# Gathering the first expert slot with one-hot matmuls, and adding the residual of two images on VectorE

## The edit

The rows of slot 0 are gathered without DRAM. For each tile VectorE compares the places with 0 to 127, which gives a one-hot matrix, and TensorE adds `hot.T @ rows` of the nine tiles into one PSUM bank; ScalarE copies it into `xs`. The scatter stays for all tiles, and slots 1 to 7 and the further ones are loaded as before, from the next load on. Row numbers become floats with an offset. `fill_slots` moves behind the norm of slot 0, the turn of slot 1 behind the second turn of slot 0, and six of seven warming matmuls ahead of the slots go. Apart from this, the residual of images 0 and 1 is added by VectorE, no longer by a matmul.

```diff
+ADDED = 2
-NO_ROW = 1 << 20
+NO_ROW = 2 * REG
@@ sync
-            for s in range(E):
-                after_slots(sp, xs_in, s, 16)
+            for s in range(1, E):
+                after_slots(sp, xs_in, s - 1, 16)
@@ tensor: project, and the new gather
-                        last = mm(dst[0:m, i * CE:(i + 1) * CE], lhs, wproj_sb[:, g, :], False, (i, g) == (n - 1, G - 1))
+                        last = mm(dst[0:m, i * CE:(i + 1) * CE], lhs, wproj_sb[:, g, :], b < ADDED and g == 0,
+                                  g == G - 1 and (b < ADDED or i == n - 1))
+            def first_rows(b):
+                t0, n = routed_tiles(b)
+                pe.wait_ge(hot_ready, b + 1)
...
+                for t in range(t0, t0 + n):
+                    m = P if t < CLS else B
+                    last = mm(FIRST_ROWS[:, 0:ROW], hot[0:m, t, :], rows[0:m, t, :], t == 0, t == CLS)
+                if b + 1 == B:
+                    last.then_inc(first_mm, 1)
@@
-                if kind == "pj":
+                if kind == "pj" and n >= ADDED:
                     first_residual(n, SPARE[kind, n])
@@
-            keep_warm(1, bank[4][:, :])
             rank(2, SPARE["rk", 2])
+            first_rows(0)
+            first_rows(1)
+            first_rows(2)
             keep_warm(1, bank[4][:, :])
             rank(3, SPARE["rk", 3])
+            first_rows(3)
             count(0, SPARE["cn", 0])
-            keep_warm(7, bank[4][:, :])
+            keep_warm(1, bank[4][:, :])
@@
             slot_turn(0)
-            for s in range(E):
+            slot_up(0)
+            slot_turn_hidden(0)
+            slot_turn(1)
+            for s in range(1, E):
                 slot_up(s)
                 slot_turn(s + 1)
-                if s:
-                    slot_down(s - 1)
+                slot_down(s - 1)
@@ scalar
-                    "pj": lambda b, _: keep_rows(b)}
...
+            act.wait_ge(first_mm, 1)
+            copy(xs[:, 0:ROW], FIRST_ROWS[:, 0:ROW]).then_inc(first_in, 1)
             slot_turned(0)
-            for s in range(E + 1):
+            slot_gate(0)
+            slot_turned_hidden(0)
+            slot_turned(1)
+            for s in range(1, E + 1):
@@ vector: second_residual, the one-hot matrices, the order
+                if b < ADDED:
+                    dve.wait_ge(h1x_ready, 1 + t + n)
+                    dve.tensor_tensor(rows[:, t:t + n, 0:C], out[:, :, 0:C], h1[:, t:t + n, :], ALU.add)\
+                       .then_inc(rows_read, 1)
+                    dve.tensor_tensor(h2_x[:, t:t + n, :], out[:, :, C:CE], h1_x[:, t:t + n, :], ALU.add)\
+                       .then_inc(rows_ready, 1)
...
+            def find_first(b):
+                t, n = routed_tiles(b)
+                dve.wait_ge(pos_ready, b + 1)
+                dve.tensor_tensor(hot[:, t:t + n, :], pos_i[:, t:t + n].unsqueeze(2).broadcast_to([P, n, P]),
+                                  spot[:, :].unsqueeze(1).broadcast_to([P, n, P]), ALU.is_equal).then_inc(hot_ready, 1)
...
             place_rows(2, SPARE["rk", 2])
             keep_probs(2)
+            find_first(2)
             choose(3, None)
             place_rows(3, SPARE["rk", 3])
             keep_probs(3)
-            fill_slots(0, SPARE["cn", 0])
+            find_first(3)
...
             slot_norm(0)
-            for s in range(E + 1):
+            fill_slots(0, SPARE["cn", 0])
+            slot_hidden(0)
+            slot_norm(1)
+            for s in range(1, E + 1):
```

More of the change, by code:

```diff
@@ L238, in build @@
         h1, h1_x = hx[:, :, 0:C], hx[:, :, C:CE]
-        rows_i = rows[:, :, :].bitcast(I32)
         stat2 = sb("stat2", [P, LATE, 6])
@@ L258, in build @@
         xs, at = carve(0, P, SLOTS * ROW)
-        xs_i = xs[:, :].bitcast(I32)
         xn3, at = carve(at, P, 2 * P)
@@ L268, in build @@
         y, at = carve(at, P, 2, C)
-        y_row = sb("y_row", [P, 2], U32)
+        y_row = sb("y_row", [P, 2], I32)
+        row_id = sb("row_id", [P, TILES], I32)
         nt, at = carve(at, 1, E * NJ + 6 * E + MORE)
@@ L275, in build @@
         wle, at = carve(at, 1, SEGS * E)
+        spot, at = carve(at, P, P)
+        spot_i, at = carve(at, P, P)
+        hot, at = carve(at, P, TILES, P)
+        spot_i = spot_i.bitcast(I32)
         idx_in, lwt_in, wft_in, k_in, int2_in, small_in, wqkv_in, attn_w_in, rout_w_in = (
@@ L321, in build @@
         grids_in, dve_done, h1_ready = (sem(n) for n in ("grids_in", "dve_done", "h1_ready"))
+        ids_made, hot_ready, first_mm, first_in = (sem(n) for n in ("ids_made", "hot_ready", "first_mm", "first_in"))
         block = ctx.enter_context(nc.Block())
@@ L370, in build @@
         SPARE["cn", 0] = SPARE["rk", 1]
+        FIRST_ROWS = VALUES[GROUPS - 2]
         PEXP = [HALVES * (b + 1) for b in range(B - 1)] + [TILES]
@@ L534, in _ @@
                 gather(px0[:, g, :], pix0, COL0 + g, px0_in if g < GATHERED - 2 else px0_last_in)
-            pool.iota(rows_i[:, 0:CLS, C + 3], [[S, B], [P, HALVES]], base=1,
-                      channel_multiplier=1).then_inc(row_ids, 1)
-            pool.iota(rows_i[0:B, CLS, C + 3:C + 4], [[0, 1]], base=0, channel_multiplier=S).then_inc(row_ids, 1)
+            pool.iota(row_id[:, 0:CLS], [[S, B], [P, HALVES]], base=1 - NO_ROW, channel_multiplier=1).then_inc(ids_made, 1)
+            pool.iota(row_id[:, CLS:TILES], [[0, 1]], base=-NO_ROW, channel_multiplier=S).then_inc(ids_made, 1)
             for b in range(B):
@@ L556, in _ @@
             pool.drain()
+            pool.iota(spot_i[:, :], [[1, P]], base=0, channel_multiplier=0).then_inc(ids_made, 1)
             pool.wait_ge(wvx_ev, 1)
@@ L623, in slot_out @@
                 pool.wait_ge(y_ready, s + 1)
-                pool.indirect_dma_start(out=out, out_offset=bass.IndirectOffsetOnAxis(ap=y_row[:, i:i + 1], axis=0),
+                pool.indirect_dma_start(out=out, out_offset=bass.IndirectOffsetOnAxis(ap=y_row[:, i:i + 1].bitcast(U32), axis=0),
                                         in_=y[:, i, :], in_offset=None, bounds_check=last_row,
@@ L918, in rank @@
                 last.then_inc(rank_mm, 1)
+            def first_rows(b):
+                t0, n = routed_tiles(b)
+                pe.wait_ge(hot_ready, b + 1)
+                pe.wait_ge(prob_ready, b + 1)
+                pe.wait_ge(rstd2_ready, b + 1)
+                pe.wait_ge(rows_ready, b + 1 if b + 1 < B else B + 1)
+                pe.wait_ge(row_ids, 2)
+                for t in range(t0, t0 + n):
[3 more added lines that the diff above has]
+                    last.then_inc(first_mm, 1)
             def count(_, dst):
@@ L1190, in keep_rows @@
                      SPARE["pj", b][0:m, 0:n * CE].rearrange("p (i c) -> p i c", i=n)[:, :, 0:C]).then_inc(rows_ready, 1)
-            work = {"xt": rows_turned, "v": values_made, "q": queries, "k": keys, "cs": class_exps, "rk": route_exps,
-                    "pj": lambda b, _: keep_rows(b)}
+            work = {"xt": rows_turned, "v": values_made, "q": queries, "k": keys, "cs": class_exps, "rk": route_exps}
             def tasks(plan):
@@ L1281, in _ @@
             then(dve.memset(wv_pad[:, :, :, D:HP], 0.0))
-            then(dve.memset(empty[:, :, :], 0.0))
-            dve.memset(empty[:, :, C + 3:C + 4].bitcast(I32), NO_ROW).then_inc(empty_ready, 1)
+            dve.memset(empty[:, :, :], 0.0).then_inc(empty_ready, 1)
             then(dve.memset(factor[:, N:S], 1.0))
@@ L1459, in second_residual @@
                 out = src[0:m, 0:n * CE].rearrange("p (i c) -> p i c", i=n)
[L1460 to L1465, removed]
+                if b < ADDED:
[4 more added lines that the diff above has]
+                       .then_inc(rows_ready, 1)
+                    dve.wait_ge(rows_read, b + 1)
+                    for i in range(n):
+                        last = dve.bn_stats(stat2[0:m, i, :], rows[:, t + i, 0:C])
+                    then(last)
+                else:
+                    for i in range(n):
+                        last = dve.bn_stats(stat2[0:m, i, :], out[:, i, 0:C])
+                    done[0] += 1
+                    last.then_inc(dve_done, 1)
+                    dve.tensor_copy(h2_x[0:m, t:t + n, :], out[:, :, C:CE]).then_inc(rows_read, 1)
+                    dve.wait_ge(dve_done, done[0])
                 for i in range(n):
@@ L1552, in place_with_probs @@
                 keep_probs(b)
+                dve.wait_ge(ids_made, 3)
+                then(dve.tensor_copy(spot[:, :], spot_i[:, :]))
+                find_first(b)
+                dve.tensor_copy(rows[:, 0:CLS, C + 3], row_id[:, 0:CLS]).then_inc(row_ids, 1)
+                dve.tensor_copy(rows[0:B, CLS, C + 3:C + 4], row_id[0:B, CLS:TILES]).then_inc(row_ids, 1)
             work = {"nt": queries_over, "cs": class_max, "ct": class_turned,
@@ L1580, in _ @@
             finish_group(GROUPS - 2)
+            find_first(1)
             finish_group(GROUPS - 1)
@@ L1590, in _ @@
             keep_probs(3)
-            fill_slots(0, SPARE["cn", 0])
```

(9 more changed lines are left out.)

## The program it belongs to

```python
h = tok_ref(x, W0, b0, W1, b1, W2, b2, Wf, bf, idx0, idx1, idx2)
h = concatenate([broadcast_to(cls_tok), h], axis=1)          # (4, 257, 192)
h = h + attn_ref(layernorm(h), w_qkv, w_proj, b_proj)
h = h + ffn_ref(layernorm(h), router_w, router_b, w1, w2, w3)

def ffn_ref(hidden_states, router_w, router_b, w1, w2, w3):
    x = hidden_states.reshape(-1, 192)
    route = softmax(x @ router_w + router_b)
    max_prob, max_ind = max(route), argmax(route)
    for e in range(8):
        xe = where(max_ind == e, x, 0.0)
        oe = silu(xe @ w1[e]) * (xe @ w2[e]) @ w3[e]
        out = out + where(max_ind == e, oe, 0.0)
    return out.astype(bfloat16) * max_prob
```

## Where the time went without the edit

| what | value |
|---|---|
| median of 3 runs | 190.85 us |
| time of the profiled execution | 192.85 us |
| its span | 190.9 us |
| mean granted TensorE clock | 0.977 |
| PE / DVE / ACT / POOL busy | 176.3 / 102.2 / 68.7 / 52.7 us |

### Profiler output for the unedited kernel

One profiled execution on the slowest core, in us unless ns is written; L12 is line 12 of the kernel. 1 busy time (PEld: TensorE's weight loads), 2 busy tenths in 40 slices (PEclk: granted clock), 3 DMA queues, 4 the chain that ended last, 5 costly groups with the idle time before them and its releaser, 6 DMA issues.

```text
span 190.9 us, 3487 instructions
## 1 busy us (share of the span) xinstructions
PE 176.3 (92%) x1204; PEld 118.0 (62%) x1204; DVE 102.2 (54%) x337; ACT 68.7 (36%) x189; POOL 52.7 (28%) x80
## 2 busy tenths in 40 slices
PE   6999999898979999999999999798899999999950
PEld 3989888597656856666666655333366666665430
DVE  6869344377565475664987867752233333333320
ACT  2130014315435645334473741610344333333420
POOL 6877774022120101101212141550001220322222
PEclk9999799999999999999999999969999999999998
DMA  5971000089999999999201000011212999100000
GB/s 186 274 196 15 5 7 4 0 249 260 255 270 258 201 298 413 407 412 402 107 5 42 0 24 21 26 64 42 63 44 61 333 362 356 45 24 21 20 19 17
DMA packets 18095, 27.71 MB, mean 145 GB/s; under 512 B 2251, under 2 KB 14141, under 8 KB 18074
## 3 DMA queue, kind: packets, MB, share of 16 engines
q1 hardware_dynamic: 16258, 24.68, 42.4%
q0 software_dynamic: 1632, 2.07, 3.8%
q10 hardware_dynamic: 184, 0.69, 1.0%
HBM read 18.51 MB, written 9.11 MB: 145 GB/s over the span
## 4 chain that ended last, share of the span: by engine, by line
issue 27%; PE 18%; POOLq 8%; DVE 3%; POOL 2%
PE psum L641 17%; POOLq L622 7%; POOL routed_rows L565 1%; POOL rows L515 1%; POOLq L616 1%; POOL out L624 1%; PE psum L826 1%; DVE nmax L1424 0%; DVE stat L1461 0%; POOLq L402 0%; DVE topi L1489 0%; DVE logits L1479 0%; DVE turn L1450 0%; DVE factor L1452 0%; PE psum L816 0%
## 5 line engine op out<-in xcount | busy, mean ns | idle before, releaser
L1424 DVE TENSOR_REDUCE nmax<-psum 128x2 f32<-128x512 f32 x32 | 20.4, 686 | 9.3 <-PE psum L641 9.3
L641 PE MATMUL psum<-wup_sb,area 64*128 64x512 f32 (+1 forms) x64 | 24.3, 629 | 0.6 <-ACT area L1076 0.6
L624 POOL DMA_INDIRECT out<-area,y_row x10 | 9.9, 990 | 50.9 <-DVE area L1618 32.5
L509 POOL DMA_INDIRECT area<-pix,idx_sb x22 | 21.3, 966 | 7.3 <-issue 6.0
L1159 ACT ACTIVATE area<-psum 128x512 f32<-128x512 f32 x32 | 17.1, 598 | 14.3 <-PE psum L641 14.3
L641 PE MATMUL psum<-heads,wqk_sb 96*128 96x257 f32 (+1 forms) x80 | 19.5, 371 | 0.7 <-ACT heads L1076 0.5
L1076 ACT ACTIVATE area<-psum 128x256 f32<-128x256 f32 (+5 forms) x26 | 12.8, 494 | 19.6 <-PE psum L988 12.4
L641 PE MATMUL psum<-heads 32*128 32x256 f32 x256 | 18.5, 399 | 0.9 <-DVE nmax L1424 0.7
L641 PE MATMUL psum<-w_sb,wup_sb 128*128 128x192 f32 x80 | 18.9, 393 | 0.0
L1609 DVE TENSOR_TENSOR area<-area,psum 128x512 f32<-128x512 f32 x10 | 6.9, 688 | 21.4 <-ACT area L1239 15.7
L641 PEld LDWEIGHTS psum<-heads,wqk_sb 96*128 96x128 f32 x80 | 12.9, 189 | 6.1 <-issue 4.0
(11 more groups left out here) (182 smaller groups left out, 274.8 us busy)
## 6 DMA issues: line engine op xcount, KB each, us to landing
routed_rows<-empty SPq DMA_DIRECT2D x8, 882.0 KB, 13.5
wup_sb<-wup SPq DMA_DIRECT2D x8, 768.0 KB, 14.2
w_sb<-w SPq DMA_DIRECT2D x8, 384.0 KB, 16.0
heads<-wup SPq DMA_DIRECT2D x4, 768.0 KB, 5.2
heads<-w SPq DMA_DIRECT2D x4, 384.0 KB, 6.4
area<-routed_rows SPq DMA_DIRECT2D x8, 98.0 KB, 1.9
k<-consts ACTq DMA_DIRECT2D x1, 660.5 KB, 4.2
wqk_sb<-wqk SPq DMA_DIRECT2D x1, 384.0 KB, 5.6
```

What stands on the lines that cost most here:

```text
L509: pool.indirect_dma_start(out=dst, out_offset=None, in_=src, in_offset=bass.IndirectOffsetOnAxis(ap=idx_sb[:, col:col + 1].bitcast(U32), a ...
L624: pool.indirect_dma_start(out=out, out_offset=bass.IndirectOffsetOnAxis(ap=y_row[:, i:i + 1], axis=0), in_=y[:, i, :], in_offset=None, bou ...
L641: return pe.matmul(dst, lhs, rhs, start=first, stop=last)
L1424: dve.tensor_reduce(nmax[:, head // HG % 2, :, head % HG], S_BANK[head][:, :].rearrange("p (i n) -> p i n", i=HALVES), AX_X, ALU.max, nega ...
```

## On the chip

New time over old: 0.983, so faster.

The kernel after took 188.14 us (median of 10 runs, 186.71 to 189.42) against 191.95 us for the kernel before beside it (10 runs, 190.34 to 193.68). The ratio is 0.983, with a 95% interval of 0.977 to 0.989: faster by 1.7%, about 3.3 us. It is the ratio of the means of fast runs alone, so the three of the kernel before that took over 193.2 us do not count in it, and it shows a little less than the 3.8 us between the medians. The profiled execution took 186.08 us, with a span of 183.9 us.

The account below looks back on a forecast made before the run. Slot 1's start, held by slot 0's DRAM trip, was taken to set the end: 190.85 - 3.4 - 1.0 = 186.5 us at full clock, 188 to 189 at low clock, about equally likely; forecast 187.3 us (185.3 to 189.6).

Parts of the forecast that it names:

- Slot 0's norm 4.6 us earlier: After routing: with slot 0 off the DRAM trip, its norm starts near 126.4 us, not 131.04, 4.6 us earlier.
- The four terms: From last places to slot 0's norm: compare 0.5 us, gathering matmuls 1.1, ScalarE copy 0.35, delay of last rank 0.4.
- Slot 1's up matmuls 3.4 us earlier: At slot 1's start: its up matmuls, following slot 0's product, start near 133.9 us, not 137.27, saving 3.4 us.
- no longer binds by much: Slot 1's rows still come through DRAM, at about 131 us, while slot 0's hidden product ends near 131.9.
- The residual 1.0 us: In attention: two identity matmuls of 0.7 to 0.9 us each leave full TensorE, VectorE adds instead; 1.0 us saved.
- the low clock in slot 0: Slot 0's turn and up matmuls partly at the lower clock: 188 to 189 us in all, about equally likely as full clock.
- a full clock: The case without a clock dip in slot 0: 186.5 us in all, about equally likely as the low clock.
- at the lower of the two levels for part of them they cost 1.5 to 2.5 us more: Slot 0's turn and up matmuls, lying where the clock was 0.77 before, take 1.5 to 2.5 us longer.

## Afterwards

### Why the prediction was right, and where it was not

**The main cause.** The kernel after is 1.7% faster because the first slot of the experts no longer waits for its rows to go out to DRAM and come back. In the kernel before, slot 0's norm came 8.36 us after the last expert choice, and VectorE idled 3.94 us for the load; with the gather by one-hot matmuls it came after 3.77 us. With the gather taken out of the new kernel again, the load of slot 0 and seven warming matmuls (matmuls that compute nothing and keep TensorE busy) put back, and all else kept, the norm came after 8.31 us, VectorE idled 7.16 us, and the kernel took 192.94 us, 1% more than before. Of the 3.9 us that the two traces differ by after the start of attention, 3.3 lie between the last expert choice and slot 1's up matmuls, and 0.6 are the residual's.

**Slot 0's norm 4.6 us earlier: measured 4.59, with errors that cancel.** The prediction added up a compare of 0.5 us, gathering matmuls of 1.1, a copy of 0.35 and 0.4 of delay of the last rank. They measured 0.56, 1.46, 0.33 and 0.2. The matmuls were undersized: those of the last image and the class rows took 1.46 us for six instructions, 0.24 us each, where the row that the estimate went by has eight in 1.47 us, 0.18 each. The delay of the rank was oversized by 0.2 us. The four terms make 2.35 us from the last place at 123.34, that is 125.7 us, and the norm was put at 126.4: 0.7 us of the forecast have no term. They measured 0.55, most of it the 0.43 us between the start of the last place and the start of the compare, in which VectorE turns counts into `pos_i`.

**Slot 1's up matmuls 3.4 us earlier: right, 3.32.** The rest of slot 0's gain went where the prediction put it: 1.27 us are lost because slot 1's norm, turn and copy follow slot 0's product. Putting the old order of these steps back, with the gather kept, brought the up matmuls 0.82 us forward. The prediction also held that slot 1's own trip through DRAM "no longer binds by much". That was so, but nothing is to spare: with one more load ahead of slot 1's, its up matmuls came 0.87 us later.

How long such a trip takes, the trace of the kernel before shows: from the start of the last scatter, which GpSimd issues (127.12 us), to SyncE's issue of slot 0's load (129.08) it took 1.96 us, and from there to the norm (131.04) again 1.96. The Trainium skill (DMA: Bandwidth & Descriptors, "Anatomy of one DMA") puts a fixed cost of about 2.0 us on each transfer issued by GpSimd, most of it the receipt of the write, which is heaviest for HBM. The 1.96 us of the scatter agree with the size; what they consist of no trace here shows.

**The residual 1.0 us: the mechanism was right, the size was not.** The stretch of attention in which TensorE lost two identity matmuls became 0.61 us shorter (72.88 to 72.27), and with the residual back on TensorE it was 72.89. The prediction had 0.7 to 0.9 us for each of the two matmuls and counted 1.0 us in all, since VectorE takes on the adds; it was still too much. What took up the rest was not tried.

**The clock: the risk was named, its price was too small and its chance too large.** The prediction gave the low clock in slot 0 even chances, at 1.5 to 2.5 us. In the first trace after it did not fall there, and the four stretches add up to the 3.9 us of a full clock (4.4 forecast). In another execution of the same kernel it stood at 1.2 GHz from 123 to 133 us, and slot 1 came 4.0 us later, so that the change gave nothing. The failing step is "at the lower of the two levels for part of them they cost 1.5 to 2.5 us more". It took the dip before, at a clock of 0.77 over 7.4 us, as the measure of the dip after. But the dip before lay on warming matmuls, and nobody waited for them. The same fourteen matmuls, in the kernel before with the dip and in the kernel without the gather at full clock:

```profile
123.60 7.97 PE L641 MATMUL psum<-k 128*128 128x512 f32 x14
120.10 6.28 PE L648 MATMUL psum<-k 128*128 128x512 f32 x14
```

They took 1.7 us longer with the dip, and slot 0's norm came 8.36 us behind the last choice against 8.31: the dip cost next to nothing. The times agree: executions of the kernel before with a mean clock of 0.997 took 190.80 and 191.01 us, those with 0.983 to 0.988 took 190.35 to 191.46. In the new kernel the same time holds the gather and the first slot, most of it is on the path, and once down the clock stayed down for 10 us. The chance was off as well: of 16 executions of the kernel after, one had a mean clock of 0.968, the one with this dip, and the other 15 had 0.986 to 0.998.

The Trainium skill (TensorE: Matmul & The Clock Gate, "What's actually happening") says that the clock has two levels, 1.2 and 2.4 GHz, and that the point of the switch to the higher one varies from run to run of the same kernel. The traces show the two levels, and a larger difference between executions: the same kernel has 1.00 from 119 to 134 us in one and 0.50 from 123 to 133 in another. That the warming matmuls have a part in keeping it up is shown by a run: without the two remaining ones the kernel took 191.70 us, 0.6% below the kernel before (interval from 1.2% below to 0.1% above) in place of 1.7%, and all ten executions had a mean clock of 0.945 to 0.974. They are no guarantee: with slot 1's load put second and both of them in place, five of ten executions had 0.932 to 0.971.

**The time.** Forecast 187.3 us (185.3 to 189.6), measured 188.14. The forecast stood on 190.85 us for the kernel before, which measured 191.95 over more runs; as a gain it was 3.6 us, against 3.3 by the ratio and 3.9 in the traces. The ratio lies within 2%, where the larger chance was laid, but its interval reaches a gain of 2.3%, so on which side of 2% the change lies is not settled. That the forecast came so near is in part luck. It stood between a full clock and a dip in slot 0, each with even chances, and the times of the kernel after do fall into two groups, at about 187 and at about 189 us; but the second is not that dip, which was seen in one execution of 16, at 191.85 us. Early in the program, in code that is not touched, the clock also falls in some executions, and the prediction had no term for this: in the trace of before it was 0.73 and 0.70 from 17 to 23 us, and attention began 3.1 us later than in the trace after. In the kernel with the old order of slots 0 and 1, the profiled execution had such an early dip and no other while TensorE had work, and took 188.59 us; four others took 186.30 to 186.59 and one 188.90. That the two groups of the kernel after differ by the same early dip is likely, and not shown, as only the profiled ones can be looked into.

### What to carry to other kernels

When the first of a row of steps waits for a trip through DRAM, only that step need be taken off it; but look at what the second step waits for, since here it gave back 1.3 of 4.6 us, 0.8 of which the order of the first two slots' steps decided. Before warming matmuls are taken out because "nobody waits for them", ask what will stand in their place: a clock dip that was free on idle work cost 4.0 us once the work of the path lay there. And compare two traces from a common mark on, not by their spans: 3.1 of the 7.0 us between these two arose before the change began.

### What the runs showed of the hardware

The clock fell soon after a gap, and a gap like it did not always bring a fall. In the execution with the dip TensorE was busy for 5.80 of the 6 us from 112 to 118, then for 0.65, 1.00, 0.72, 0.19 and 1.00 of the single microseconds, and the clock fell at 123; it then stayed at 0.50 over windows that were 1.00 busy (124 to 126, and 128 to 132, with 1.44 of 2 us in between) before it rose at 133. In the first trace of the same kernel the gap at the same place was as deep, a busy share of 0.13, and the clock stayed at 1.00:

```profile
120.00:121.00 1.00, 0.13 (x1) 0.13 (x2) 0.78 (x4) 0.99 (x2) 0.13 (x1) 1.00 0.26 91
```

In the kernel before, TensorE was busy for 0.54 and 0.08 of the microseconds from 121 and 122, then ran an unbroken row of matmuls, and the clock was down only from about 124 to 128 us. For a tile of 128 rows the gather, 196 float columns wide, cost TensorE 0.4 to 0.5 us (1.57 us for four tiles and 0.93 for two at full clock); GpSimd took 0.91 to 1.12 us to issue the scatter of one.
